# Weight operands of a two-layer interaction net: unmixed product accumulated into transposed banks, all weight work placed ahead of group 0

### Which function is being tuned?

```python
e = stack([tbl_f[ids[:, f]] for f in range(26)], axis=1)      # 512 x 26 x 32
x1 = einsum('bik,bjk,hij->bhk', e, e, W1) + b1                # W1: 128 x 26 x 26
x2 = einsum('bik,bjk,hij->bhk', x1, e, W2) + b2               # W2: 128 x 128 x 26
z  = concatenate([x1, x2], axis=1).sum(-1)                    # 512 x 256
h  = relu(concatenate([z, dense_ctx], axis=1) @ W_top1 + b_top1)
h  = relu(h @ W_top2 + b_top2)
y  = h @ W_top3                                               # 512 x 1
```

### What was edited?

- The part of the weights that needs no sum of mixed products ("unmixed") was computed as 141 extra columns of each `mix` product, copied out to `prod` by ScalarE, and added by VectorE (`add_unmixed`, and the end of `own_terms`). Now `mix` products have 211 columns, and the unmixed part is a product of a weight tile `w1c` or `w1xc` with up to 512 columns of W2, written in the transposed layout straight into the bank of `v`. The merged terms of `vh` are added to it by products with the identity (`start=False`) where transposes stood.
- All banks of `v` are made before group 0's T blocks, not after and between them; VectorE forms the mixed and own terms before `build_a(0)`.
- The second step of the one-hots goes behind `build_b(0)`; one lookup of group 1 goes between the T blocks of group 0; ScalarE fills R for group 0 after the evictions of `v`; the memset of R is one; the counts of the warm-up products change.

```diff
-WARM_CTX, WARM_T = 9, 14
+WARM_CTX, WARM_MIX, WARM_T = 20, 4, 12
+V_AHEAD = 3
...
-        turns = [("pre", n) for n in range(EARLY)] + [("t", n) for n in range(TB)]
+        turns = [("pre", n) for n in range(len(pre))] + [("t", n) for n in range(TB)]
...
-            dve.memset(R[:, NT // 2:NT, :, :], 0.0).then_inc(zeroed, 1)
+            dve.memset(R[:, :, :, :], 0.0).then_inc(zeroed, 1)
             one_hot()
+            mixed_terms(0)
             split_wt1c()
-            one_hot_rest()
+            mixed_terms(1)
+            own_terms(0)
+            own_terms(1)
             build_a(0)
             pick(0)
             build_b(0)
-            mixed_terms(0)
-            add_unmixed(0)
-            mixed_terms(1)
-            add_unmixed(1)
-            own_terms(0)
-            own_terms(1)
+            one_hot_rest()
             pick(1, 0, 1)
...
-                    last = pe.matmul(ps[:, 0:PR + MIX], w2t[:, c, :], w1_of[c // NH], start=True, stop=True)
+                    last = pe.matmul(ps[:, 0:MIX], w2t[:, c, :], w1_of[c // NH], start=True, stop=True)
...
+            def v_unmixed(n):
+
+                kind, c, m = pre[n]
+                ps = bank_of("pre", n)
+                pe.wait_ge(*bank_free("pre", n))
+                if kind == "v_ac":
+                    for i in range(2):
+                        first, end = (0, HALF) if i == 0 else (HALF, MC)
+                        js = slice((1 - i) * NH + c, (1 - i) * NH + c + m)
+                        pe.matmul(ps[first:end, 0:m * H], w1xc[:, first:end], w2t[:, js, :].rearrange("p j h -> p (j h)"),
+                                  start=True, stop=False)
                 else:
...
+                    pe.matmul(ps[:, 0:m * H], w1c[:, :], w2t[:, c:c + m, :].rearrange("p j h -> p (j h)"),
+                              start=True, stop=False)
+
+            def v_mixed(n):
...
+                for i in range(m):
+                    last = pe.matmul(ps[0:r, i * H:(i + 1) * H], v[:, c + i, :], ident[:, :], start=False, stop=(i == m - 1))
                 last.then_inc(pre_done, 1)
...
                 if first:
                     pe.wait_ge(t_out, TB * (g + 1))
-                    pe.wait_ge(pre_out, LATE)
+                    pe.wait_ge(pre_out, len(pre))
                     across(start=True)
-                    for n in range(LATER, len(pre)):
-                        prepare(n)
-                    pe.wait_ge(pre_out, LATER)
                     inner(0, NH)
...
             for n in range(EARLY):
                 prepare(n)
-                if n == at[("mix", OH_FIRST_AT, 1)]:
-                    look_up(0)
-            look_up(1, 0, 1)
+            pe.wait_ge(w1_ready, 2)
+            pe.wait_ge(w1x_copied, 2)
+            pe.wait_ge(pre_out, at[("small", 0, 0)] + 1)
+            for n in range(EARLY, EARLY + V_AHEAD):
+                v_unmixed(n)
+            look_up(0)
+            for n in range(EARLY, len(pre)):
+                v_mixed(n)
+                if n + V_AHEAD < len(pre):
+                    v_unmixed(n + V_AHEAD)
             keep_warm(WARM_T, bank_of("t", 3), bank_free("t", 3))
             for n in T_AT:
+                if n == NB:
+                    look_up(1, 0, 1)
                 t_block(0, n, True)
-            for n in range(EARLY, LATER):
-                prepare(n)
             z_group(0, True)
```

More of the change, by code:

```diff
@@ L49 @@
 OH_AT = (3, 5)
-WARM_CTX, WARM_T = 9, 14
+WARM_CTX, WARM_MIX, WARM_T = 20, 4, 12
+V_AHEAD = 3
 RING = 4
 MIX = NX + NH * NH
-PR = NIN + NX + NIN + 1
-PR_ACROSS, PR_OWN, PR_ONE = NIN, NIN + NX, PR - 1
 GR = NH * NF + NH * NH
@@ L76 @@
 R_ACT = (0, 1)
-OH_FIRST, OH_FIRST_AT = 2, 18
+OH_FIRST = 2
 T_AT = tuple(range(0, NB, 2)) + tuple(range(NB, TB))
@@ L116, in build @@
         w1 = sb("w1", [P, NF, NF])
-        w2_room = sb("w2_room", [P, NF * PR])
-        prod = w2_room[:, :].rearrange("p (j w) -> p j w", w=PR)
         w2t = sb("w2t", [P, NF, H])
[L122 to L126, removed]
+        w1s = sb("w1s", [P, MIX + NX])
+        w1x = [w1s[:, 0:NX], w1s[:, MIX:MIX + NX]]
+        w1ab = w1s[:, NX:MIX].rearrange("p (u v) -> p u v", v=NH)
+        w1_of = [w1s[:, 0:MIX], w1s[:, NX:MIX + NX]]
+        w1c = sb("w1c", [P, 2 * HALF])
+        w1xc = sb("w1xc", [P, MC])
         w1g = sb("w1g", [P, GR])
@@ L190, in build @@
         vh_mixed = sem("vh_mixed")
-        vh_ready = sem("vh_ready")
+        w1x_copied = sem("w1x_copied")
         zeroed = sem("zeroed")
@@ L236, in build @@
         pre += [("v_ac", j, n) for j, n in cut(NH, 4)]
-        LATE = len(pre)
         pre += [("v_in", j, n) for j, n in cut(NH, 4)]
-        LATER = len(pre)
         pre += [("v_in", NH + j, n) for j, n in cut(NH, 4)]
         at = {b: n for n, b in enumerate(pre)}
-        turns = [("pre", n) for n in range(EARLY)] + [("t", n) for n in range(TB)]
+        turns = [("pre", n) for n in range(len(pre))] + [("t", n) for n in range(TB)]
         def picks(g):
             return [("oh", n) for n, pair in enumerate(OH_PAIRS) if pair[0] == g]
-        turns += [("pre", n) for n in range(EARLY, LATE)]
-        turns += [("pre", n) for n in range(LATE, len(pre))] + [("z1", 0), ("h1", 0)]
+        turns += [("z1", 0), ("h1", 0)]
         for g in range(1, G):
@@ L377, in _ @@
             dve.memset(vh_ac[:, :, NX:HALF], 0.0)
+            dve.memset(w1c[:, SGL:ONE], 0.0)
+            dve.memset(w1c[:, ONE + 1:HALF], 0.0)
+            dve.memset(w1c[:, HALF + SGL:2 * HALF], 0.0)
+            dve.memset(w1xc[:, NX:HALF], 0.0)
             dve.memset(t_ac[P // 4:HALF, :, :], 0.0).then_inc(gap_zeroed, 1)
@@ L391, in _ @@
                 dve.wait_ge(ctx_split, 2 * n + 3)
-            dve.memset(R[:, 0:NT // 2, :, :], 0.0)
             dve.wait_ge(w1_in, 16)
@@ L407, in _ @@
                 d0 = o * (NF + 1)
-                pairs_of = w1p[1 - c]
+                pairs_of = w1c[:, c * HALF:c * HALF + NIN]
                 dve.tensor_copy(pairs_of[:, 0:NH], w1flat[:, d0:d0 + (NH - 1) * (NF + 1) + 1:NF + 1])
                 for col, p, q, n in inner_pairs():
[L411 to L417, removed]
+                    last = dve.tensor_tensor(pairs_of[:, col:col + n], w1[:, o + p, o + q:o + q + n],
+                                             w1[:, o + q:o + q + n, o + p], ALU.add)
             last.then_inc(w1_ready, 1)
@@ L463, in mixed_terms @@
                      0, Q1, Q1, Q2).then_inc(vh_mixed, 1)
[L465 to L474, removed]
             def own_terms(c):
@@ L492, in own_terms @@
                 last.then_inc(vh_mixed, 1)
[L494 to L499, removed]
             def to_one_hot(n0, n1, step):
@@ L677, in prepare @@
                     if c == 0:
-                        pe.wait_ge(w1_ready, 3)
-                        pe.wait_ge(pre_out, at[("small", 0, 0)] + 1)
+                        keep_warm(WARM_MIX, h1p[:, 0, :])
+                        pe.wait_ge(w1_ready, 1)
                         pe.wait_ge(w2_in, 16)
-                    last = pe.matmul(ps[:, 0:PR + MIX], w2t[:, c, :], w1_of[c // NH], start=True, stop=True)
+                    last = pe.matmul(ps[:, 0:MIX], w2t[:, c, :], w1_of[c // NH], start=True, stop=True)
                 elif kind == "wg":
-                    pe.wait_ge(w1_ready, 4)
+                    pe.wait_ge(w1_ready, 3)
                     for i in range(GC):
@@ L686, in prepare @@
                         last = pe.transpose(ps[0:w, i * H:(i + 1) * H], w1g[:, GOFF[i]:GOFF[i] + w], ident[:, :])
-                else:
[L688 to L694, removed]
+                last.then_inc(pre_done, 1)
+            def v_unmixed(n):
[8 more added lines that the diff above has]
+                                  start=True, stop=False)
+                else:
+                    pe.matmul(ps[:, 0:m * H], w1c[:, :], w2t[:, c:c + m, :].rearrange("p j h -> p (j h)"),
+                              start=True, stop=False)
+            def v_mixed(n):
+                kind, c, m = pre[n]
+                ps = bank_of("pre", n)
+                if kind == "v_ac":
+                    pe.wait_ge(vh_mixed, 2)
+                else:
+                    pe.wait_ge(vh_mixed, 3 if c < NH else 4)
+                r, v = (MC, vh_ac) if kind == "v_ac" else (P, vh_in)
+                for i in range(m):
+                    last = pe.matmul(ps[0:r, i * H:(i + 1) * H], v[:, c + i, :], ident[:, :], start=False, stop=(i == m - 1))
                 last.then_inc(pre_done, 1)
@@ L737, in look_up @@
                     if g == 1:
-                        pe.wait_ge(picked_out, n)
+                        pe.wait_ge(picked_out, n - 1 if n == OH_FIRST else n)
                     if g > 1:
@@ L777, in z_group @@
                     look_up(1, 1)
-                    pe.wait_ge(pre_out, len(pre))
                     inner(NH, NF, stop=True).then_inc(z2_done, 1)
@@ L895, in take_out @@
                 if kind == "small":
-                    for d in range(2):
```

(16 more changed lines are left out.)

### What did one profiled run look like?

How to read it: one execution, slowest core, us unless ns; L and a number is a source line. 1 busy time by engine, 2 the same in 40 slices (tenths; PEclk the granted TensorE clock), 3 DMA queues, 4 the chain that set the end, 5 groups by cost and what they waited for, 6 DMA issues and landing times.

```text
span 151.2 us, 5226 instructions
## 1 busy us (share of the span) xinstructions
PE 129.4 (86%) x2218; PEld 114.8 (76%) x2218; DVE 99.8 (66%) x338; ACT 74.1 (49%) x201; POOL 87.9 (58%) x96
## 2 busy tenths in 40 slices
PE   5534999983998589998999969999997998599994
PEld 5423566743987579998879969978996997499992
DVE  6889583999999999799179939808993970000000
ACT  1220588486777874619639301374910045490042
POOL 3787777777788777777777777777777000000000
DMA  5986438620013120100114221001431000311000
GB/s 122 386 153 169 114 138 221 179 75 15 17 17 59 52 70 14 18 13 14 17 18 75 53 57 13 13 17 17 88 81 21 4 0 4 54 47 49 0 0 1
DMA packets 9065, 9.36 MB, mean 62 GB/s; under 512 B 3089, under 2 KB 8047, under 8 KB 8862
## 3 DMA queue, kind: packets, MB, share of 16 engines
q1 hardware_dynamic: 5678, 7.55, 17.5%
q0 software_dynamic: 2816, 1.45, 7.1%
q10 hardware_dynamic: 548, 0.04, 0.3%
HBM read 7.99 MB, written 1.04 MB: 60 GB/s over the span
## 4 chain that ended last, share of the span: by engine, by line
PE 46%; DMA 18%; DVE 17%; SPq 10%; ACT 4%; issue 3%; DVEq 0%
PE h2y L760 8%; PE h2y L765 8%; DMA octet<-in_octet_ids 8%; PE ring L716 7%; DMA gram<-gram_scratch 6%; DVE l L583 5%; PE h2y L829 5%; DMA gram_scratch<-t_in 4%; SPq L322 3%; SPq L318 3%; PE ring L744 3%; PE ring L753 3%; PE ring L694 2%; PE ring L717 2%; DVE vh_in L456 2%
## 5 line engine op out<-in xcount | busy, mean ns | idle before, releaser
L358 POOL DMA_INDIRECT emb<-in_tbl,idx x88 | 87.1, 990 | 28.4 <-issue 26.5
L760 PE MATMUL h2y<-t_in,v_in 128*128 128x128 f32 x208 | 24.3, 276 | 0.0
L760 PEld LDWEIGHTS h2y<-t_in,v_in 128*128 128x128 f32 x208 | 23.7, 192 | 0.2
L940 ACT COPY t_in<-ring 128x416 f32<-128x416 f32 x32 | 15.3, 536 | 11.4 <-PE ring L717 11.2
L681 PE MATMUL ring<-w1s,w2t 128*128 128x352 f32 x52 | 17.8, 504 | 3.5 <-DVE w1s L417 3.5
L716 PEld LDWEIGHTS ring<-r,l 64*64 64x64 f32 x512 | 16.5, 134 | 4.6 <-issue 2.2
L716 PE MATMUL ring<-r,l 64*64 64x52 f32 x512 | 18.3, 220 | 1.7 <-issue 1.2
L717 PE MATMUL ring<-r,l 64*64 64x52 f32 x512 | 18.5, 221 | 0.0
L681 PEld LDWEIGHTS ring<-w1s,w2t 128*128 128x128 f32 x52 | 10.9, 211 | 9.7 <-DVE w1s L417 3.6
L717 PEld LDWEIGHTS ring<-r,l 64*64 64x64 f32 x512 | 16.6, 134 | 0.0
L583 DVE TENSOR_TENSOR l<-sg_b,l 128x192 f32<-128x192 f32 (+5 forms) x72 | 16.1, 298 | 0.1
(11 more groups left out here) (142 smaller groups left out, 208.7 us busy)
## 6 DMA issues: line engine op xcount, KB each, us to landing
w2t<-in_L_rec_W SPq DMA_DIRECT2D x1, 1664.0 KB, 7.1
emb<-in_tbl,idx POOLq DMA_INDIRECT x88, 2.9
wt<-in_W_top SPq DMA_DIRECT2D x2, 512.0 KB, 8.9
small_tbl<-in_tbl SPq DMA_DIRECT2D x8, 125.0 KB
octet<-in_octet_ids SPq DMA_DIRECT2D x1, 750.0 KB
gram_scratch<-t_in SPq DMA_DIRECT2D x4, 169.0 KB
gram<-gram_scratch SPq DMA_DIRECT2D x4, 126.0 KB
w<-in_L_rec_W SPq DMA_DIRECT2D x1, 338.0 KB, 7.4
```

What stands on the lines that cost most here:

```text
L358: pool.indirect_dma_start(out=emb[:, g, f * K:(f + 1) * K], out_offset=None, in_=a[f"tbl_{f}"][:, :], in_offset=bass.IndirectOffsetOnAxis( ...
L760: last = pe.matmul(z2p, v_in[:, j, :], t_in[:, j, :], start=(start and j == j0), stop=(stop and j == j1 - 1))
L940: act.copy(t_in[:, :, :].rearrange("p j (t q) -> p j t q", q=4)[:, :, t0:t0 + BLK, 2 * h:2 * h + 2], ps[:, 0:BLK * 2 * NF].rearrange("p (t ...
```

### How long did it take before?

| what | before |
|---|---|
| median of 3 runs (range) | 152.65 us (152.35 to 153.08) |
| span of the profiled execution | 151.2 us |
| TensorE matmuls busy | 129.4 us (86%) |
| VectorE busy | 99.8 us (66%) |
| ScalarE busy | 74.1 us (49%) |
| GpSimd busy (88 gathers: 87.1) | 87.9 us (58%) |
| granted TensorE clock in every stretch looked at | 1.00 of full speed |
| first T block of group 0 | 40.92 us |
| z2 of group 0 ends | 67.3 us |
| first T block of group 3 | 123.9 us |

### Faster or slower?

New time over old: 1.031, so slower.

| what | before | after |
|---|---|---|
| median (range), 4 runs each | 152.87 us (152.35 to 153.29) | 158.03 us (157.71 to 158.29) |
| ratio after to before, 95% interval | | 1.031 (1.026 to 1.037) |
| span of the profiled execution | 151.2 us | 156.1 us |
| TensorE matmuls busy | 129.4 us | 140.8 us |
| VectorE busy | 99.8 us | 94.9 us |

The kernel became slower by 3.1%. VectorE and ScalarE have less to do, TensorE has 11.4 us more. The last row says where to look: what follows group 0 takes 0.6 us less than before, so the 4.9 us of span are made before its z2 ends, where 5.5 us are lost.

The account below looks back on a forecast made before the run. VectorE feeding TensorE bounds before group 1, then TensorE, gathers close behind. Saving 5.3 us, less 2.2 later start and 0.5 lookup, ends group 0's z 2.5 us earlier; 2.1 off 152.65 gives 150.5 us, range 149.6 to 152.0.

Parts of the forecast that it names:

- What falls away on the path: Between group 0's last T block and z products: 3.9 us of transposes and evictions plus 1.42 us of transposes, 5.3 us saved.
- VectorE's part of the delay: Before build_a(0): 8.2 us moved ahead, 4.8 us moved behind, a 1.8 us idle stretch partly filled; T blocks some 2.2 us later.
- The lookup put between the T blocks: Group 0's T blocks: one lookup placed between them costs 0.5 us.
- begin some 2.2 us later, near 43: Group 0's T blocks: estimated start after the change, with group 0's operands built later on VectorE.
- keep ahead of VectorE: Before group 0: 211-column products instead of 352, and one 0.34 us eviction instead of two, stay ahead of VectorE.
- the way to a slower time: 512-column products, twelve evictions and weight terms delay group 0's T blocks 7 us: 154.6 us; slower by over 0.5%, chance 0.10.
- The clock, the second term that was put at nothing: TensorE's granted clock: the prediction states no term for it.
- The limit by the gathers: Group 3: VectorE waits 2.42 us for gathers; only 1.9 us can be passed on, plus perhaps 0.6 us gained by gathers.
- The passing on of group 0's time: After group 0's z, ending 2.5 us earlier: layers and T blocks of group 1 follow it; gathers decide how much survives.

### Why was the prediction wrong?

The forecast was 150.5 us with a gain of 2.1; measured were 158.03 us against 152.87, 5.2 us slower. The main cause: with all weight banks made ahead of group 0, the operand R of group 0's T blocks (TensorE's sums of triples, which come before the z products) was full at 47.7 us in place of 40.8, because ScalarE could fill R only behind twelve evictions that waited for 15 us of weight products on TensorE. So the T blocks started 6.9 us later, more than the 5.1 us of weight work that the change took out behind them. The granted clock of TensorE, which fell to half ahead of the T blocks and again in the first z products, cost about 3 us on top.

- What falls away on the path. The forecast took 5.3 us of transposes, evictions and gap off the stretch between T blocks and z. Measured: 3.7 and 1.4, together 5.1 us. Right.
- VectorE's part of the delay. The forecast counted moved weight terms against adds dropped, the second one-hot step moved back and an idle stretch filled, 2.2 us in sum. Group 0's build started 2.1 us later, at 29.3 in place of 27.2. The number is right, in part by luck: its terms, 8.2 − 4.8 − 1.8, give 1.6 us, and the other 0.5 came from a term that it left out, the single memset of R (2.83 us), which ended the first one-hot step at 17.8 in place of 17.4 us.
- The lookup put between the T blocks. The forecast gave it 0.5 us. In the kernel with the first part of R filled early, at full clock, the T blocks up to the last copy of them took 11.1 us in place of 10.7: 0.4 us. Right.
- The step that failed: from VectorE's delay alone the forecast concluded that the T blocks "begin some 2.2 us later, near 43", and that products and evictions "keep ahead of VectorE". They did for the 26 products of W2, whose evictions ran from 11.0 to 20.3 us. The banks after them had no term in the sum. From 26.8, when VectorE had the first merged terms ready, to 41.9 TensorE made weight banks, 15 us almost without a pause: an identity product takes 0.22 us where the transpose it replaces took 0.12 (13 in 1.61 us), 39 of them 8.8 us, and the unmixed products, 0.86 us for 512 columns, made up the other 6.0. The last eviction came at 42.4, and only then did ScalarE begin R, 5.4 us of fills. With 27 of the 39 identity products left out (and with them most merged terms of the result), and more warm-up products, R was full at 43.1, the T blocks started at 43.6 and the kernel took 151.9 us, ratio 0.992 (0.987 to 0.996). So the start near 43 is what comes out when the evictions do keep ahead. How much of the delay the unmixed products make was not tried.
- The fills' place in the queue. With the first fill moved ahead of the last eight evictions the T blocks started at 46.7, 1.1 us earlier, and the kernel took 155.19 us; the rest of that gain came through the clock, which stayed full. The forecast named the twelve evictions ahead of the fills, with the 512-column products and the weight terms, as the way to a slower time: a start 7 us late, z2 of group 0 ending 2 us late, 154.6 us. It gave all slower outcomes together a chance of 0.10. That mechanism is the one that happened: a start 6.9 us late, less the 5.1 us that fell away, with 0.4 us for the lookup, makes 2.2 us. Its time missed 3.4 us, most of it the clock, about 3.3 us (1.4 in the T blocks, 1.9 in the first z products).
- The clock, the second term that was put at nothing. The forecast had it full throughout, as in the profile of the kernel before. The late R left TensorE idle for 2.4 us, and with no weight work to do while ScalarE copied the last T blocks it was idle for 2.0 us again. After each the granted clock was 0.50, the 1.2 GHz level. From first T block to end of z2 it took 24.9 us, and 21.9 to 22.6 us in two kernels in which the clock stayed full there: 2.3 to 3.0 us of the loss. With more warm-up products and nothing else changed, one execution with a mean clock of 1.00 took 155.26 us, still 2.3 above the kernel before, so the clock alone is not the cause. The Trainium skill's page "TensorE: Matmul & The Clock Gate", section "HAM oscillation — how this bites in real kernels", tells of a kernel in which every wait for data lets the clock fall to half and the next tile starts cold. By that, the trace agrees for these two stretches, with 0.50 after both and 4.80 us in place of 2.90 for the same 26 products; it does not for all: 2.0 us of idle time ahead of z in the kernel with the early fill, and 3.2 us before the lookup of group 0 in the kernel before, left the clock at 1.00.
- The limit by the gathers. The forecast capped the gain at what VectorE's wait for the gathers in group 3 allowed (1.9 us). It never came to bear in the changed kernel: in group 3 VectorE no longer waited for gathers, and TensorE came 4.9 us after R was ready. The last gather ended 1.4 us earlier than before (115.7 in place of 117.1 us), where the forecast had 0.6. The kernels with the early fill or fewer identity products, which are faster, have that wait again, 2.0 to 2.3 us.
- The passing on of group 0's time. From the end of its z2 to the end of the span it took 83.9 us before and 83.3 after, 83.4 to 83.8 in the kernels with an early fill or more warm-up products, 82.5 with fewer identity products and 84.1 with the new order and the old arithmetic: what group 0 loses, the kernel loses, to within 1.4 us. Here the forecast's picture, with layers and T blocks of group 1 following z2, held.

With the early fill and seven warm-up products before z together the kernel took 153.9 us, ratio 1.006 (1.001 to 1.011). So the two edits together take back 4.1 of the 5.2 us and leave the change about as fast as the kernel before, not faster. The T blocks still start 5.4 us late there, behind TensorE's weight phase, ScalarE's copies after it, and VectorE's 2.1 us.

The new order with the old arithmetic (products of 352 columns, transposes, adds on VectorE) took 166.01 us against 153.02. So the order costs time without the identity products too. But there VectorE was the late engine: it waited 6.6 and 2.0 us for ScalarE's copies, carried the adds, and released the T blocks at 55.7 us, while ScalarE stood idle for 5.6 us ahead of the second fill. The same order costs on another queue in each arithmetic.

### What carries over to other kernels?

When work is moved ahead of the operands of the first group, do the sum for every in-order queue that those operands pass through, not only for the engine that was the bound: here the delay of VectorE's build was 2.1 us as forecast, and R, whose fills stood behind evictions that follow TensorE, was full 6.9 us late. Ask too what the moved work leaves behind: the weight work behind the T blocks cost 5.1 us where it stood, but with it gone TensorE was idle for 2.0 us ahead of z and ran the first z products at half clock, 1.9 us of the gain. An identity matmul that adds in float32 is not a transpose at the same price: it took 0.22 us where the transpose took 0.12, and adds moved from VectorE to TensorE in this way lengthen whatever waits behind TensorE.

### What was not expected of the hardware?

- A float32 transpose is one record in the trace and takes 0.12 us in a run of 13; the accumulating product with the same identity is two records and takes 0.22 us. The Trainium skill's page "TensorE: Matmul & The Clock Gate", section "Part 4: PE-mode transpose", calls a transpose a matmul with a transpose mode on and the identity as one operand. The trace agrees on the operands, and in float32 the transposes took about half the time of the products with the identity.
- The length of an idle stretch alone did not tell whether the clock would fall: about 2.0 us before z left it at 1.00 in one kernel (first z products 3.17 us) and at 0.50 in another (4.80 us); the stretch of 1.8 to 1.9 us ahead of the merged products kept the full clock in one kernel and dropped it in another, where four identity products took 1.74 us in place of 1.12; and 3.2 us in the kernel before were followed by 1.00.
- The mean granted clock alone did not tell the time either: executions of the kernel before had means of 0.94 to 0.99 at 152.0 to 154.1 us, with no order between the two (0.966 at the fastest, 0.955 at the slowest). Where in those executions the clock was low is not on record.
